# POOL in place of ACT makes the next chunk's mask pieces in a graph attention kernel

### What is the reference?

```python
adj = jnp.maximum(adjacency_matrix, jnp.eye(n))
keys, queries, values = (jnp.einsum('nj,hjk->hnk', node_matrix, W) for W in (Wks, Wqs, Wvs))
atts = jnp.einsum('hqk,hmk->hqm', queries, keys) / key_dim ** 0.5
atts = atts - 1e+16 * (1.0 - adj)[None, :, :]
atts = jax.nn.softmax(atts, axis=-1)
return jnp.einsum('hqm,hmk,hko->qo', atts, values, Wo)
```

### What does the change do?

Each step of POOL's attention program gets the two mask pieces, as `tensor_scalar` instructions that multiply and add, behind its low half of group 3 and ahead of its work on the step's output. ACT's two activations for them, after its groups 1 and 3, are gone. POOL's program over the steps is written out in full, where it was in loops. DVE's, PE's and SP's programs stay as they are.

```diff
+        def written_out(pair_of_steps):
+
+            for c in range(CHUNKS):
+                for pair in range(PAIRS):
+                    last = c == CHUNKS - 1
+                    nxt = c % 2 if pair < PAIRS - 1 else None if last else 1 - c % 2
+                    pair_of_steps(c * H + pair * 2, c, pair, c % 2, nxt, last)
+
...
                     for group in POOL_GROUPS:
                         low_half(s, group)
+                    if not last:
+                        mask_pieces(s + H, pair * 2 + u, 1 - parity)
                     o = out_sb[:, u]
                     g.wait_ge(out_copied, s + 3)
...
+            def mask_pieces(n, k, parity):
+
+                g.wait_ge(stage_in, 32 * (n + 1 - H))
+                for turned in range(2):
+                    g.tensor_scalar(masks[parity][:, turned, bass.ds(k * PIECE, PIECE)], stage[:, turned, :],
+                                    MASKED, -MASKED, ALU.mult, ALU.add).then_inc(piece_done, 1)
+
             g.sem_inc(att_done, 2)
             g.sem_inc(pool_lo_done, 2)
-            over_pairs(g, pair_of_steps)
+            written_out(pair_of_steps)
...
-            def mask_piece(n, k, parity, turned):
-
-                a.wait_ge(stage_in, 32 * (n + 1 - H))
-                a.activation(masks[parity][:, turned, bass.ds(k * PIECE, PIECE)], stage[:, turned, :],
-                             ACT.Identity, bias=lift[:, 0:1], scale=MASKED).then_inc(piece_done, 1)
...
                         exponents(s, g)
-                        if g in (1, 3) and not last:
-                            mask_piece(s + H, pair * 2 + u, 1 - parity, g // 2)
```

### What does the profiler show before the change?

One profiled execution on the slowest core, in us unless ns is written; L12 is line 12 of the kernel. 1 busy time (PEld: TensorE's weight loads), 2 busy tenths in 40 slices (PEclk: granted clock), 3 DMA queues, 4 the chain that ended last, 5 costly groups with the idle time before them and its releaser, 6 DMA issues. The chain is left out here.

```text
span 2495.3 us, 76967 instructions
## 1 busy us (share of the span) xinstructions
PE 2162.6 (87%) x23837; PEld 1750.0 (70%) x23838; DVE 1983.7 (79%) x4548; ACT 1775.2 (71%) x2572; POOL 510.8 (20%) x510
## 2 busy tenths in 40 slices
PE   4959999999999999999999999999999976526993
PEld 2627777777777777777777777777777754415883
DVE  4638998899898898889998999888988957673445
ACT  2448888788887888888887888888888763312541
POOL 2001111111111111111111111111111118404772
PEclk9979999999999999999999999999999988757997
DMA  5762223222322232223332333223222125414666
GB/s 143 172 185 69 85 74 90 79 82 74 94 77 76 82 93 78 75 82 91 80 86 72 82 89 86 73 76 93 81 76 65 34 87 198 129 42 85 149 148 211
DMA packets 190039, 239.88 MB, mean 96 GB/s; under 512 B 78752, under 2 KB 146080, under 8 KB 189600
## 3 DMA queue, kind: packets, MB, share of 16 engines
q1 hardware_dynamic: 177488, 207.87, 31.2%
q0 software_dynamic: 8832, 26.22, 3.4%
q10 hardware_dynamic: 3536, 3.41, 0.4%
HBM read 141.09 MB, written 29.49 MB: 68 GB/s over the span
## 5 line engine op out<-in xcount | busy, mean ns | idle before, releaser
L641 ACT ACTIVATE prob<-scores 128x768 f32<-128x768 f32 (+1 forms) x832 | 725.6, 872 | 162.3 <-PE scores L714 140.1
L555 DVE TENSOR_TENSOR prob_hl<-prob,prob_hl 128x768 f16<-128x768 f32 (+1 forms) x728 | 750.7, 1031 | 9.3 <-ACT prob_hl L643 9.2
L712 PE MATMUL scores<-Q,K 128*128 (+1 forms) x2704 | 741.5, 274 | 14.0 <-issue 3.1
L713 PE MATMUL scores<-Q,K 128*128 128x256 f16 x2704 | 739.9, 274 | 0.0
L643 ACT ACTIVATE prob_hl<-scores 128x768 f16<-128x768 f32 (+1 forms) x832 | 727.5, 874 | 1.7 <-PE outp L730 1.7
L542 DVE CUSTOM_DVE_ANT_0 ring<-ring,mask 128x512 f32<-128x512 f32 (+1 forms) x784 | 498.6, 671 | 134.4 <-PE ring L691 125.9
L728 PE MATMUL outp<-V,prob_hl 128*128 (+1 forms) x5408 | 587.7, 222 | 2.5 <-DVE prob_hl L555 2.1
L691 PE MATMUL ring<-K,Q 128*128 (+2 forms) x1456 | 492.2, 372 | 92.5 <-DVE blockmax L542 45.8
L730 PE MATMUL outp<-V,prob_hl 128*128 (+1 forms) x5408 | 565.8, 194 | 0.0
L728 PEld LDWEIGHTS outp<-V,prob_hl 128*128 128x128 f16 x5408 | 493.6, 98 | 14.2 <-DVE prob_hl L555 3.0
L730 PEld LDWEIGHTS outp<-V,prob_hl 128*128 128x128 f16 x5408 | 484.6, 99 | 20.4
(11 more groups left out here) (181 smaller groups left out, 1954.3 us busy)
## 6 DMA issues: line engine op xcount, KB each, us to landing
K<-K SPq DMA_DIRECT2D x104, 416.0 KB, 3.9
stage<-in_adj SPq DMA_DIRECT2D x97, 416.0 KB, 3.3
stage<-in_adj_t SPq DMA_DIRECT2D x97, 416.0 KB, 4.1
stage<-in_we POOLq DMA_DIRECT2D x16, 512.0 KB, 5.1
q_dram<-qk SPq DMA_DIRECT2D x52, 128.0 KB, 2.4
K<-qk SPq DMA_DIRECT2D x52, 128.0 KB, 2.4
Q<-q_dram SPq DMA_DIRECT2D x104, 64.0 KB, 3.3
att_dram<-att SPq DMA_DIRECT2D x52, 128.0 KB, 2.2
```

Of the source, the lines that this page charges most:

```text
L555: v.tensor_tensor(prob_hl[:, g % 2, LO, 0:cols], prob[:, g % 2, 0:cols], prob_hl[:, g % 2, HI, 0:cols], ALU.subtract).then_inc(lo_done, 1)
L641: a.activation(prob[:, g % 2, 0:cols], scores[:, g % 2, 0:cols], ACT.Exp)
L712: pe.matmul(o, K[:, h, t * P:(t + 1) * P], Q[:, parity, h, :], start=True, stop=False)
L713: pe.matmul(o, K2[:, u, t * P:(t + 1) * P], Q2[:, u, :], start=False, stop=False)
```

### What were the times without the change?

| | |
|---|---|
| time, median of 3 runs | 2500.82 us (2500.12 to 2504.42) |
| time of the profiled execution | 2497.34 us |
| its span in the trace | 2495.3 us |
| PE busy | 2162.6 us, 87% |
| DVE busy | 1983.7 us, 79% |
| ACT busy | 1775.2 us, 71% |
| POOL busy | 510.8 us, 20% |
| 600 to 1890 us, inside the attention (1290 us): PE, DVE, ACT, POOL busy | 1233.12, 1150.89, 1089.01, 191.71 us |

### What was expected?

Attention was taken to bound the kernel, with PE busy nearly all the time. The sum was 2501 + 67 (wait at chunk changes) - 10 (ACT relieved) = 2558 us, range 2532 to 2582.

### What happened to the run time?

Run time went up by 5.0%.

The kernel after takes 2625.86 us (median of 4 runs, 2623.6 to 2629.92) where the one before takes 2500.47 us beside it: a ratio of 1.0503, with a 95% interval of 1.0482 to 1.0524, so 125 us slower. The profiled execution took 2629.92 us with a span of 2627.7 us, 132.4 us longer than the span before.

The account below looks back on a forecast made before the run.

Parts of the forecast that it names:

- the wait at each change of chunk: Last step of each chunk: DVE's diagonal waits for POOL's piece 15, PE stands still too; 5.6 us, twelve times: 67 us.
- The delay of DVE's block 7: At a change of chunk: DVE's block after the diagonal starts at about 1755.9, not 1750.27, 5.6 us later.
- DVE slowed by POOL's memory traffic: Attention: named only as part of what the range 2532 to 2582 us covers, with no size of its own.
- The step on ACT: Two mask pieces of about 1.0 us leave ACT in 96 steps; almost none comes back, 0.1 us a step, 10 us.

### Why was the prediction wrong?

The prediction was 2558 us, in a range of 2532 to 2582; measured were 2626. The direction held, but the loss is more than twice the one forecast: 125 us for 57.

**The main cause of the slowdown is the wait at each change of chunk.** DVE may raise the diagonal of the second tile only when 15 of the 16 mask pieces are made, and POOL makes piece 15 behind its low half of group 3, where ACT had made it behind group 1. DVE waits 5.0 us, twelve times, and PE and ACT wait in its wake. With only the pieces of each chunk's last step on POOL the kernel took 2584 us against 2499, so this costs 85 us. This step was foreseen as 12 x 5.6 = 67 us.

- The delay of DVE's block 7 was right: 5.6 us forecast, 5.58 measured. Two errors in it cancel. A piece took POOL 0.89 us and not 1.4 (a row of an operation with two tensor inputs was a poor guide for one with one), and the diagonal took 0.73 us and not 0.21. The diagonal, too, reads two SBUF tensors and began while POOL's second piece ran.
- What was mis-sized is what a stall costs: the steps grew by 7.6 us each on the mean, and by 7.3 with only these pieces on POOL, not by 5.6. In a stall looked at PE stood still for 5.6 us, its granted clock was 0.50 over the next 6 us (1.2 of 2.4 GHz), and three matmuls of 256 columns took 0.64 us where they take 0.33. PE was busy for 4.21 of these 6 us, so an estimate of what the clock took, at twice the time for each matmul, is half of that, 2.1 us. That the remaining 1.7 to 2.0 us are the clock's is read from these rows; no run took the clock away alone. The Trainium skill, page TensorE: Matmul & The Clock Gate, section What's actually happening, names the same two levels, and that an idle PE falls to the lower.

**The term that was missing is the hold-up of DVE by POOL in every ordinary step.** The prediction named "DVE slowed by POOL's memory traffic" as a part of its range and gave it no price. It is about 0.5 us in a step, 48 us in all: with POOL making the pieces in seven steps of eight, and no wait at the change of chunk, the kernel took 2538 us, 39 more than the kernel before; with POOL's reading pieces replaced by memsets at the same place it took 2491. The subtraction of group 4's low half, with both inputs in SBUF, went from 0.96 to 1.58 us where it came behind POOL's second piece, and DVE, about nine tenths busy, passed that on to the step. In the kernel before POOL ran beside DVE too, but POOL's low half of group 3 fell beside block maxima, which have one SBUF input and kept their 0.7 us; one of DVE's 728 low halves began while POOL ran. Beside memsets DVE keeps its 0.95 us. Who starts first pays nothing: with a wait between POOL's two pieces DVE came first in 51 of 84 steps, POOL's piece was the longer one there, and the kernel took 2514 us instead of 2538. The Trainium skill, page SBUF — State Buffer, section Who interferes with whom, states that these two kinds of instruction contend, with a read of SBUF by GpSimd as the condition, and that the one issued first blocks the other; 0.95 us beside memsets and 1.58 us behind a reading piece bear out the first, the 51 and 33 steps the second.

That such a hold-up exists, and how long it can be, stood in the trace of the kernel before, in its expert stage, where DVE subtracts to get a low half of `hid` (two inputs in SBUF) while POOL splits the weights:

```profile
2066.78 0.69 DVE L1077 TENSOR_TENSOR hid_hl<-hid,hid_hl 128x512 f16<-128x512 f32 x1 [14.06 <-ACT hid_hl L1257]
...
2090.49 4.11 DVE L1077 TENSOR_TENSOR hid_hl<-hid,hid_hl 128x512 f16<-128x512 f32 x1
...
2090.29 1.91 POOL L1021 TENSOR_TENSOR w<-stage,one 128x1024 f32 x1
2092.15 1.89 POOL L1022 TENSOR_TENSOR w<-stage,one 128x1024 f32 x1
```

With POOL idle DVE's subtraction takes 0.69 us; begun behind the first of two POOL instructions in a row it takes 4.11 us and ends 0.56 us behind the second.

**The step on ACT was right.** The prediction said that ACT's pieces lie where it waits for PE's scores, and that 10 of their some 190 us come back. With ACT's mask activations cut to 8 columns, and POOL left alone, 7 us came back.

Summed by the runs: 85 us for the wait and its clock, 48 to 50 for the held-up subtractions, less some 7 to 11 for ACT, make 122 to 128 us, against 125. More directly, the two parts of the change measured by themselves, 85 us for the last steps and 39 us for the others, make 124. The written-out program of POOL costs nothing that shows: it is in the run with memsets, which is faster than the kernel before.

### What carries over to other kernels?

Before work moves to an idle engine, list who waits for its product and find the earliest of them; the mean slack of a step says nothing about the one step in eight where the product is needed soon. Price a move to POOL with a second question: which DVE instructions with two SBUF inputs fall beside POOL instructions that read SBUF, since the one that comes second waits until the other is done, and two of POOL's in a row can hold DVE through both (4.11 us for 0.69). And a stall of a busy PE can cost more than its length: here 5.6 us of it cost 7.3 to 7.6, with the granted clock at 0.50 behind it.

### What did the runs show of the hardware?

- Order decides who pays. POOL's two pieces in one go let DVE wait (1.58 us for 0.96); with a wait of POOL for its own first piece between them DVE came first in 51 of 84 steps (in 6 without it), POOL's pair took 2.48 us in such a step instead of 1.85, and the kernel 24 us less.
- A held-up instruction shows in the trace as a longer instruction, not as idle time: DVE's busy time rose by 42 us although its program is the same.
- POOL's memset of 832 bfloat16 columns took 0.79 us, hardly less than the 0.89 us of reading, scaling and writing as many.
